# Second phase of a four-layer kernel: filters in row and column tiles, axis changes through DRAM, fixed banks, a new order of jobs

## The diff under test

Up_h and up_w are now issued as two matmuls with 64 rows each, in rows 0 to 63 and 64 to 127 of TensorE, each into its own bank. Down_w is issued as four matmuls of 64 rows and 32 columns a bank, two banks together. The turns between up_h and up_w and between down_w and down_h are dropped; their place is taken by a store of 1 MB to DRAM and a load of 1 MB, twice an image, with pieces of 512 B at one end (2 KB for the second store). Each job has a fixed bank out of 2 to 7, and the slots of the jobs are new. Below is the core of the diff; left out are helpers that count jobs by bank, and the slots of the leaky relu and of the norm on VectorE and ScalarE (15, 18, 19, 21 and 21, 14).

```diff
-    (0, "v0", "this"), (1, "turn_x0", "last"), (1, "v1", "this"), (3, "turn_x1", "last"), (4, "up_h0", "last"),
-    (6, "up_h2", "last"), (7, "up_h1", "last"), (7, "up_h3", "last"), (9, "turn_h0", "last"), (10, "turn_h1", "last"),
-    (11, "turn_h2", "last"), (12, "turn_h3", "last"), (13, "up_w0", "last"), (14, "up_w1", "last"), (14, "up_w2", "last"),
-    (15, "up_w3", "last"), (15, "white0", "next"), (16, "up_w4", "last"), (16, "down_w0", "last"), (17, "up_w5", "last"),
-    (17, "white1", "next"), (19, "up_w6", "last"), (19, "mean0", "next"), (20, "up_w7", "last"), (20, "down_w1", "last"),
-    (22, "var0", "next"), (22, "down_w2", "last"), (23, "down_w3", "last"), (25, "turn_w0", "last"), (25, "turn_w1", "last"),
-    (26, "turn_w2", "last"), (26, "qk0", "next"), (27, "turn_w3", "last"), (27, "qk1", "next"), (28, "qk2", "next"),
-    (28, "down_h0", "last"), (31, "qk3", "next"), (32, "down_h1", "last")]
+    (1, "turn_x0", "last", 6), (1, "turn_x1", "last", 7), (2, "up_h0", "last", 6), (2, "up_h1", "last", 7), (3, "up_h2", "last", 6),
+    (3, "up_h3", "last", 7), (4, "v0", "this", 6), (5, "v1", "this", 7), (7, "white0", "next", 6), (9, "white1", "next", 7),
+    (12, "mean0", "next", 6), (13, "up_w0", "last", 6), (13, "up_w1", "last", 7), (15, "var0", "next", 6), (16, "up_w2", "last", 6),
+    (16, "up_w3", "last", 7), (17, "up_w4", "last", 2), (17, "up_w5", "last", 3), (19, "up_w6", "last", 6), (19, "up_w7", "last", 7),
+    (20, "down_w0", "last", 2), (20, "down_w1", "last", 3), (22, "down_w2", "last", 2), (22, "down_w3", "last", 3),
+    (23, "qk0", "next", 4), (24, "qk1", "next", 5), (25, "qk2", "next", 4), (26, "qk3", "next", 5),
+    (30, "down_h0", "last", 6), (32, "down_h1", "last", 7)]
+BANK_B = {name: bank for _, name, _, bank in JOBS_B}
...
+        up_dram = nc.dram_tensor("up_dram", (UP * HS, WS, P), F32, kind="Internal").ap()
+        down_dram = nc.dram_tensor("down_dram", (WS, UP * HS, P), F32, kind="Internal").ap()
...
                 if last:
+                    for k in range(2):
+                        for j in range(2):
+                            moved_b(sp, i, f"up_h{2 * k + j}")
+                            sp.sem_inc(s_passed, 1)
+                        for b in range(2):
+                            sp.dma_start(up_dram.rearrange("h (j b) c -> b h j c", b=2)[b, :, 8 * k:8 * k + 8],
+                                         u_h[64 * b:64 * b + 64, 4 * k:4 * k + 4, :, :].rearrange("p m r c -> p (m r) c")).then_inc(s_upst, 16)
+                    wait_alone(sp, s_upst, 4 * 16 * i)
+                    for a in range(4):
+                        sp.dma_start(z_h[WS * a:WS * (a + 1), :, :], up_dram[16 * a:16 * (a + 1)].rearrange("k w c -> w k c"))\
+                            .then_inc(s_upin, 16)
+                    for e in range(2):
+                        for j in range(2):
+                            moved_b(sp, i, f"down_w{2 * e + j}")
+                            sp.sem_inc(s_passed, 1)
+                        for q in range(4):
+                            sp.dma_start(down_dram.rearrange("w (r b e d k) c -> r d e w b (k c)", r=2, b=2, e=2, d=2)[q // 2, q % 2, e],
+                                         d_w[WS * q:WS * (q + 1), :, :].rearrange("p (b e k) c -> p e b (k c)", b=2, e=2)[:, e])\
+                                .then_inc(s_downst, 16)
+                    wait_alone(sp, s_downst, 8 * 16 * i)
+                    for k in range(2):
+                        sp.dma_start(z_w[:, 8 * k:8 * k + 8, :], down_dram.rearrange("(j w) h c -> (w h) j c", w=2)[:, 8 * k:8 * k + 8])\
+                            .then_inc(s_downin[k], 16)
...
-                    for s in range(NCH // 2):
-                        normalize(s, i)
                 if nxt:
                     pool.wait_ge(s_mixin, 16 * (i + 2))
                     if this:
-                        moved_before_b(pool, i, "white1")
+                        moved_last_b(pool, i, "white0", "white1")
                     nc.gpsimd.tensor_tensor(mix_bd[:, :, :], same_group[:, :, :],
                                             mix_in[:, :].unsqueeze(1).broadcast_to([P, NGRP, G]), ALU.mult).then_inc(s_mixbd, 1)
                 if this:
-                    for s in range(NCH // 2, NCH):
+                    for s in range(NCH):
...
+                    if k == 0 and not (isinstance(i, int) and i == 1):
+                        act.wait_ge(s_upst, 4 * 16 * (i - 1))
+                    ins = nc.scalar.activation(u_h[:, 4 * (k // 2):4 * (k // 2) + 4, k % 2, :], bank.rearrange("p (k c) -> p k c", c=P), ACT.Copy)
...
-                    ins = nc.scalar.activation(z_h[:, 4 * k:4 * k + 4, :], bank.rearrange("p (k c) -> p k c", c=P), ACT.Copy)
...
-                    ins = nc.vector.tensor_copy(d_w_h[:, 16 * k:16 * k + 16, :], bank.rearrange("c (h w) -> c h w", w=WS))
-                elif kind == "turn_w":
-                    ins = nc.vector.tensor_copy(z_w[:, quarter, :], by_chunk)
+                    if k == 0 and not (isinstance(i, int) and i == 1):
+                        dve.wait_ge(s_downst, 8 * 16 * (i - 1))
+                    at_w = 4 * (2 * (k % 2) + k // 2)
+                    ins = nc.vector.tensor_copy(d_w[:, at_w:at_w + 4, :], by_chunk)
...
-                at = pos_b(i, name)
-                bank = banks[:, 6 + at % 2, :]
-                if not (isinstance(i, int) and i < 0 and at < 2):
-                    pe.wait_ge(s_bmoved[at % 2], jobs_before(i, jobs_b, 2) + at // 2)
+                bank, own = banks[:, BANK_B[name], :], BANK_B[name]
+                paired = kind in ("up_h", "up_w", "down_w")
+                for other in ([name, kind + str(k + 1)] if paired else [name]) if not (paired and k % 2) else []:
+                    at = BANK_B[other]
+                    pe.wait_ge(s_bmoved[at], before_in(i, at) + in_bank(i, other))
+                    if at in (2, 3) and roles(i)[0]:
+                        pe.wait_ge(s_exp2, NCH * (i + 1))
+                    if at in (4, 5) and roles(i)[0]:
+                        pe.wait_ge(s_t2m[at - 4], NCH * (i + 1))
...
                 elif kind == "up_h":
-                    moved_b(pe, i, f"turn_x{k // 2}", but=at % 2)
-                    for c in range(2):
-                        ins = nc.tensor.matmul(bank[:, 2 * P * c:2 * P * (c + 1)], z_x[:, 2 * k + c, :],
-                                               up_m[:, :, :].rearrange("p b o -> p (b o)"), start=True, stop=True)
-                elif kind == "turn_h":
+
+                    moved_b(pe, i, f"turn_x{k // 2}", but=own)
+                    r = k % 2
+                    ins = nc.tensor.matmul(bank, up_m[64 * r:64 * r + 64, 2 * r:2 * r + 2, :].rearrange("p b o -> p (b o)"),
+                                           z_x[64 * r:64 * r + 64, 4 * (k // 2):4 * (k // 2) + 4, :].rearrange("p k c -> p (k c)"),
+                                           start=True, stop=True)
+                elif kind == "up_w":
                     if k == 0:
-                        moved_b(pe, i, "up_h2", "up_h3", but=at % 2)
-                    for c in range(4):
-                        hc = 4 * k + c
-                        ins = nc.tensor.transpose(bank[:, c * P:(c + 1) * P], chunk(a_h, hc), ident[:, :])
-                elif kind == "up_w":
-                    moved_b(pe, i, f"turn_h{k // 2}", but=at % 2)
-                    ins = nc.tensor.matmul(bank, up_m[:, 2 * (k % 2):2 * (k % 2) + 2, :].rearrange("p b o -> p (b o)"),
-                                           z_h[:, 4 * (k // 2):4 * (k // 2) + 4, :].rearrange("p k c -> p (k c)"), start=True, stop=True)
+                        pe.wait_ge(s_upin, 4 * 16 * i)
+                    r = k % 2
+                    ins = nc.tensor.matmul(bank, up_m[64 * r:64 * r + 64, 2 * r:2 * r + 2, :].rearrange("p b o -> p (b o)"),
+                                           z_h[64 * r:64 * r + 64, 4 * (k // 2):4 * (k // 2) + 4, :].rearrange("p k c -> p (k c)"),
+                                           start=True, stop=True)
                 elif kind == "down_w":
-                    pe.wait_ge(s_leaky, 4 * (i - 1) + k + 1)
-                    for c in range(8):
-                        ins = nc.tensor.matmul(bank[:, c * 2 * WS:(c + 1) * 2 * WS], a_w[:, c % 2, 4 * k + c // 2, :],
-                                               down_m[:, :, :].rearrange("p b o -> p (b o)"), start=True, stop=True)
-                elif kind == "turn_w":
-                    if k == 0:
-                        moved_b(pe, i, "down_w2", "down_w3", but=at % 2)
-                    for c in range(4):
-                        wc = 4 * k + c
-                        ins = nc.tensor.transpose(bank[:, c * P:(c + 1) * P], chunk(d_w, wc), ident[:, :])
+
+                    b = k % 2
+                    pe.wait_ge(s_leaky, 4 * (i - 1) + 2 * (k // 2) + 2)
+                    pe.sem_inc(s_passed, 1)
+                    for q in range(4):
```

(124 more changed lines are left out.)

## The program it belongs to

```python
def _L2_conv_ref(x, gn_w, gn_b, qkv_w, qkv_b, proj_w, proj_b):      # attention, one head of 128 channels
    mean, var = jnp.mean(x, (1, 2, 3), keepdims=True), jnp.var(x, (1, 2, 3), keepdims=True)
    h = (x - mean) * jax.lax.rsqrt(var + EPS)
    hf = (h * gn_w[None, :, None, None] + gn_b[None, :, None, None]).reshape(B, C, S)
    q, k, v = jnp.split(jnp.einsum('bcs,oc->bso', hf, qkv_w) + qkv_b, 3, axis=-1)
    attn = jax.nn.softmax(jnp.einsum('bqc,bkc->bqk', q, k) * C ** (-0.5), axis=-1)
    out = jnp.einsum('bsc,oc->bso', jnp.einsum('bqk,bkc->bqc', attn, v), proj_w) + proj_b
    return x + out.transpose(0, 2, 1).reshape(B, C, H, W)

def _L3_conv_ref(input, bias, up_filter, down_filter):              # 12 taps, first along W, then along H
    out = input + bias[None, :, None, None]
    out = _sep_upfirdn(out, up_filter * 2, 2, 1, UP_PAD)            # 32 x 32 -> 64 x 64
    out = jax.nn.leaky_relu(out, 0.2) * np.float32(2.0 ** 0.5)
    return _sep_upfirdn(out, down_filter, 1, 2, DOWN_PAD)           # 64 x 64 -> 32 x 32
```

## The kernel as it stood

| what | value |
|---|---|
| profiled execution, own time | 2918.53 us |
| its span | 2916.7 us |
| PE busy over the span | 2759.0 us (95%) |
| DVE, ACT, POOL busy over the span | 65%, 59%, 18% |
| mean granted TensorE clock | 0.96 of full speed |
| second phase, one iteration (2183.5 to 2254.2 us): PE busy | 69.41 of 70.70 us |
| the same iteration: DVE, ACT, POOL busy | 33.91, 31.75, 13.35 us |
| the same iteration: clock, DMA share, rate | 1.00, 0.04, 15 GB/s |

### Its profile

How to read it: one execution, slowest core, us unless ns; L and a number is a source line. 1 busy time by engine, 2 the same in 40 slices (tenths; PEclk the granted TensorE clock), 3 DMA queues, 4 the chain that set the end, 5 groups by cost and what they waited for, 6 DMA issues and landing times.

```text
span 2916.7 us, 49454 instructions
## 1 busy us (share of the span) xinstructions
PE 2759.0 (95%) x14986; PEld 1372.1 (47%) x14986; DVE 1883.4 (65%) x2161; ACT 1716.6 (59%) x3200; POOL 527.5 (18%) x629
## 2 busy tenths in 40 slices
PE   5999999999999999999999958999999999999998
PEld 2333333333333333333333334666666666666666
DVE  6788778878877887787788803444444444444444
ACT  1777777777777777776777734444444444444442
POOL 3220221122122112112202001111111111111110
PEclk6899999999999999999999978999999999999998
DMA  3123223222322232332232200000000000000000
GB/s 58 31 60 67 52 50 68 60 44 62 69 49 53 61 60 46 64 68 53 48 66 53 47 20 15 8 15 14 14 14 29 14 14 14 14 14 14 14 8 15
DMA packets 63793, 112.50 MB, mean 39 GB/s; under 512 B 32008, under 2 KB 35080, under 8 KB 63752
## 3 DMA queue, kind: packets, MB, share of 16 engines
q1 hardware_dynamic: 63752, 111.97, 17.7%
HBM read 34.25 MB, written 17.33 MB: 18 GB/s over the span
## 4 chain that ended last, share of the span: by engine, by line
PE 89%; ACT 5%; DVE 2%; issue 1%; DMA 1%; POOL 0%; SPq 0%; ACTq 0%; POOLq 0%; DVEq 0%
PE banks L1121 21%; PE banks L1133 18%; PE banks L1260 8%; PE banks L1272 8%; ACT probs L745 5%; PE banks L1283 4%; PE banks L1219 4%; PE banks L1214 4%; PE banks L1048 2%; PE banks L1230 2%; PE banks L1246 2%; PE banks L1204 2%; PE banks L1045 1%; PE banks L1037 1%; PE banks L1058 1%
## 5 line engine op out<-in xcount | busy, mean ns | idle before, releaser
L901 DVE TENSOR_REDUCE neg_max<-banks 128x1 f32<-128x1024 f32 x1024 | 1236.4, 1222 | 298.0 <-PE banks L1110 293.8
L745 ACT ACTIVATE probs<-banks 128x512 f32<-128x512 f32 x2048 | 1092.8, 599 | 404.4 <-PE banks L1121 401.3
L1121 PE MATMUL banks<-qs,ks 50*128 50x512 f32 x2048 | 790.4, 458 | 61.0 <-ACT probs L745 59.5
L1110 PE MATMUL banks<-ks,qs 48*128 48x512 f32 x2048 | 797.0, 466 | 14.1 <-DMA ks<-parts 10.6
L1121 PEld LDWEIGHTS banks<-qs,ks 50*128 50x128 f32 x2048 | 330.4, 188 | 743.7 <-ACT probs L745 427.4
L1133 PE MATMUL banks<-probs,v_ones 128*32 128x512 f32 x4096 | 562.1, 622 | 0.0
L1110 PEld LDWEIGHTS banks<-ks,qs 48*128 48x128 f32 x2048 | 334.2, 191 | 31.6 <-DVE neg_max L901 17.1
L1260 PE MATMUL banks<-qk 128*128 128x512 f32 x512 | 263.6, 607 | 19.3 <-DVE parts L975 16.8
L991 DVE TENSOR_REDUCE neg_max<-banks 128x1 f32<-128x1024 f32 x128 | 156.7, 1225 | 167.7 <-PE banks L1260 167.7
L1272 PE MATMUL banks<-probs,v_new 128*128 128x512 f32 x512 | 258.9, 603 | 0.0
L790 ACT ACTIVATE qk<-banks,qkv_b 128x512 f32<-128x512 f32 x64 | 44.0, 688 | 251.5 <-PE banks L1246 251.5
(11 more groups left out here) (177 smaller groups left out, 2953.2 us busy)
## 6 DMA issues: line engine op xcount, KB each, us to landing
qs<-parts SPq DMA_DIRECT2D x384, 64.0 KB, 2.3
ks<-parts SPq DMA_DIRECT2D x384, 64.0 KB, 2.3
x_in<-in_x SPq DMA_DIRECT2D x16, 512.0 KB, 3.3
heads_out<-pv SPq DMA_DIRECT2D x256, 32.0 KB
x_res<-in_x SPq DMA_DIRECT2D x16, 512.0 KB, 4.1
inv<-inv_dram SPq DMA_DIRECT2D x16, 512.0 KB
xc_dram<-centered SPq DMA_DIRECT2D x16, 512.0 KB, 4.8
x_in<-xc_dram SPq DMA_DIRECT2D x16, 512.0 KB, 3.5
```

Source lines behind the costliest of these rows:

```text
L745: nc.scalar.activation(probs[:, g % RING, q, :], banks[:, ring_bank(i, j), :], ACT.Exp, scale=SCALE0).then_inc(s_exp, 1)
L901: nc.vector.tensor_reduce(neg_max[:, p % 2, j, c:c + 1], banks[:, 2 * j:2 * j + 2, :].rearrange("n a m -> n (a m)"), AX_X, ALU.max, negate ...
L1110: ins = nc.tensor.matmul(banks[:, 2 * (t % 2) + k, :], qs[r:r + KROWS, p, c * P:(c + 1) * P], ks[r:r + KROWS, p, k * HALF:(k + 1) * HALF], ...
L1121: nc.tensor.matmul(bank, ks[r:r + KROWS + 2, p, c * P:(c + 1) * P], qs[r:r + KROWS + 2, p, k * HALF:(k + 1) * HALF], start=True, stop=True ...
```

## Forecast, written ahead of the run

TensorE was taken to bound the second phase: 12 us of filters saved less 5.5 us of waits, 6.5 us an iteration, 104 us over 16 images, about 2810 us. Predicted: 2805 us, range 2715 to 2890.

## On the chip

Change in run time: -3.8%.

The changed kernel takes 2807.38 us (median of 4 runs, 2801.22 to 2809.48), the kernel before 2918.64 us: a ratio of 0.9616, 95% interval 0.9597 to 0.9635, or 111 us less. The profiled execution spans 2807.5 us where that of before spans 2916.7 us.

The account below looks back on a forecast made before the run.

Parts of the forecast that it names:

- The sum as written: Whole kernel: 12 us less filter work minus 5.5 us of waits is 6.5 us, over 16 images 104 us.
- The main cause: Second phase: TensorE sets the pace; its filters fall from 25.2 to 12.4 to 14.4 us, about 12 us an iteration.
- The waits for the trips through DRAM: Ahead of up_w and down_h: trips of 14 to 20 us leave TensorE waiting 3 to 4 us an iteration.
- The waits at the start: Slots 1 to 3: turn_x, its move, up_h and its move follow closely, 1 to 2 us more waiting.
- plus or minus: Drain of the last image, which now waits for four transfers: left as an uncertainty without a size.

## Afterwards

### Why the prediction was right, and where some of its steps missed

The prediction was 2805 us, 2715 to 2890, faster with a chance of 0.86; measured were 2807.38 us. The main cause was foreseen; that the total comes so close is partly luck, because errors of opposite sign met. The sum as written, 104 us off 2917.6, gives 2814 us, where the text has about 2810 and then 2805.

**The main cause held.** The prediction said that TensorE sets the pace of the second phase, and that its filters would shrink from 25.2 to between 12.4 and 14.4 us an image. They went from 25.2 to 12.9 us, by the starts in the two traces: two row tiles side by side in 1.06 us instead of 1.72, eight tiles of down_w in 1.02 to 1.14 us instead of 3.46, and 32 transposes gone. This shorter work of TensorE is the main cause of the 111 us. With up_h and up_w alone put back on all rows the kernel took 2857.66 us, and with down_w alone in its old form 2880.16 us, against 2807.38 us, so 50 and 73 us hang on these two parts. The turns that are gone are worth the remaining 3.5 us of filter time an image; they were not tried by themselves.

The Trainium skill, TensorEngine Tiling (Array Packing), section Theoretical Speedup, gives up to 2x where a dimension is at most 64 and up to 4x where it is at most 32. This trace shows 1.6x for the row pairs (1.72 to 1.06 us). The same page, section Key Properties, says that changing the tiling mode drains the engine. The trace agrees in kind: the matmul behind each group of tiles takes 0.96 us to the next start, and the turn just ahead of one 0.53; with full matmuls in the place of the row tiles these were 0.86 and 0.44.

**The waits for the trips through DRAM did not come.** The prediction put a store and a load of 1 MB at 14 to 20 us and expected TensorE to wait 3 to 4 us an iteration for them. It waits for neither in the loop. The transfers were sized nearly right: from the first issue of the first store (2212.05 us) to the landing of the whole load (2225.97) there are 13.9 us. The overlap was not, since the first half of the store is already under way while up_h still runs; so from the end of the last move of up_h (2215.37 us) only 10.6 us are left, and the first up_w starts at 2231.48. Loading the data twice showed the same room: 7.0 us more in the trip lengthened TensorE's wait by 1.7 us only, so some 5.3 us were spare. The second trip has 1.4 us (its first half lands at 2260.56 us, down_h starts at 2261.91): the same doubling there took the kernel to 2910.85 us.

**The waits at the start were right, others were not foreseen.** The prediction gave 1 to 2 us to slots 1 to 3, where transposes, moves and filters follow closely; the trace has 0.78, 0.19 and 0.74 us, 1.7 together. It did not name the waits ahead of up_w (1.08 us for bank 6, taken by the mean one slot earlier, and 0.70 us for the variance in the same bank) and of down_w (0.35 us). With nine jobs moved to other slots and nothing else the kernel took 2771.21 us, 36 us less, and the waits of the loop fell from 53.8 to 19.4 us: most of them belong to the slots chosen.

**Two terms were missing from the sum.** The kernel before waited 1.29 us at the head of 13 of the 14 looped iterations for the move of down_h1, which the next scores do not need. Jobs of all kinds shared two banks, and the wait counted the moves out of them; its count had to hold for the loop's first iteration too, ahead of which no down_h had run, and so it was one job too strict everywhere else. With fixed banks only the projection uses banks 4 and 5, and the count is exact. With this wait alone made exact, the kernel before took 2886.93 us instead of 2916.88. So this wait, with the half clock that followed six of 13 times, cost 2.1 us an iteration (69.64 to 67.53), a quarter of the change's gain there. The prediction had the wait in view as 1.3 us of idle time in 70.7 but did not put it in the sum. (The 70.70 us that the table of before calls an iteration hold one of 69.04 us, from 2186.70 to 2255.74, and 1.7 us of its neighbour.) The other term is the last image, which nothing covers: from the end of the last filter job of the image before it to the end of TensorE's work were 37.7 us (2874.86 to 2912.55) and are now 51.6 (2751.76 to 2803.33). The chain there holds 12.1 us of waiting for the first load and 9.1 for the second. The clock adds to it: the mean granted clock of this stretch was 0.85 and is 0.53, so that nearly all of the 24.1 us of matmuls left there run at half the clock; at full clock they would take an estimated 12. The prediction left this at "plus or minus".

The sum by the traces, one looped iteration: 12.3 us of filters and 2.1 of the head wait come off; 3.8 us of waits come back, 1.0 for the restarts behind them (start to start the gaps are 4.8 us), and 0.8 for the matmuls behind eight groups of tiles. That is 8.8 us, where 8.5 are measured; the other 0.3 are the turns ahead of the three groups that start without a wait, 0.53 us each where 0.44 is usual. Times 14 that is 120 us, less 10 outside the loop. The prediction had 12 less 5.5, 6.5 us, times 16: 104 us.

### What to carry to other kernels

Where one engine is busy 98% of an iteration, time that is taken out of it counts until new waits take its place: here 14.4 us of filters and of one wait came off an iteration, and 5.9 came back. What comes back is found in the few places where its next job needs a result one slot old: look at each such neighbour before the slots are fixed. A trip through DRAM is judged from its last input to its first use; here one trip had 5.5 us to spare and the other 1.4 by their landings, and doubling a load confirmed which was which. Count the last image apart, since nothing covers its trips, and check waits that count over shared banks: one that is too strict by one job cost 30 us here.

### What the runs showed of the hardware

- A short wait of TensorE can cost more than its length. Behind waits of 1.29 us the granted clock fell to half (2.4 to 1.2 GHz) in six of 13 iterations, 1.7 us each; behind waits of 1.1 us never in the 14 iterations of the loop, which all took 61.1 us; behind waits of 2.5 to 3.2 us ahead of up_w in 12 of 14; behind waits of 2.5 to 3.5 us ahead of down_h in all 14, where some 2.7 us of waiting made an iteration 6.4 us longer.
- Float32 matmuls in eight tiles of 64 rows and 32 columns overlap: eight with 512 columns take 1.02 us, where one full one takes 0.86 us. Two tiles of 64 rows take 1.06 us. A group of tiles among full matmuls costs 0.1 us more on either side of it.
- A load of 1 MB from DRAM in pieces of 512 B, issued as four transfers of 256 KB, landed 3.3 to 5.1 us after each issue (4.4 by the page), and as a whole 6.6 us after the first issue; a second such load behind it ended its issues 7.0 us later.
